# Routing: centring moved into the weights, tiles split on TensorE, and the last quarter's gates chosen in the next stage

### Which function is being tuned?

```python
def _layernorm(x, axis=-1, eps=1e-05):
    m = jnp.mean(x, axis=axis, keepdims=True)
    v = jnp.var(x, axis=axis, keepdims=True)
    return (x - m) / jnp.sqrt(v + eps)
...
h = h + _L0_attn_ref(_layernorm(h), L0_attn_c)
h = h + _L0_ffn_ref(_layernorm(h), router_w, w1, b1, w2, b2)   # 8 experts, top 2
...
logits = tokens @ router_w.T
probs = jax.nn.softmax(logits, axis=-1)
rw, re = jax.lax.top_k(probs, 2)
rw = rw / jnp.maximum(rw.sum(-1, keepdims=True), 1e-12)
combine = zeros((N, E)).at[arange(N)[:, None], re].set(rw)
out = tokens
for e in range(E):
    y = jax.nn.gelu(tokens @ w1[e] + b1[e], approximate=False) @ w2[e] + b2[e]
    out = out + combine[:, e:e + 1] * y
```

### Which lines change?

The mean is no longer subtracted from the tile: the variance comes from the sum and the sum of squares of the raw tile, and the matrix I - 1/64 is multiplied into the up weights, the router's weights and the residual's identity. The squares no longer wait for the centred tile. ScalarE copies the turned tile out twice, rounded and in full; the logits come from the full copy alone. TensorE subtracts the rounded copy inside the accumulator (a product with minus the identity, added to the transposes), and ScalarE copies that out as the low part. The gates lie in DRAM as whole rows by group, so a quarter takes 4 stores instead of 16, and a group's gates 2 loads instead of 1. The fourth quarter's choice, turn and stores move into groups 0 to 3 of `experts`. Warm-up: 8 products at the end of `route` and 6 in `experts`, where there were 16.

```diff
+                def moments(t):
+                    q = t % 2
+                    if t >= 2:
+                        dve.wait_ge(normed, t - 1)
+                    nc.vector.tensor_reduce(total[q][:, :], group(t), axis=AX_X, op=ALU.add).then_inc(summed, 1)
+                    dve.wait_ge(summed, t + 1)
+                    nc.vector.scalar_tensor_tensor(out=mean_square[q][:, :], in0=total[q][:, :], scalar=-1.0 / D,
+                                                   in1=total[q][:, :], op0=ALU.mult,
+                                                   op1=ALU.mult).then_inc(mean_squared, 1)
+                    dve.wait_ge(squared, t + 1)
+                    nc.vector.tensor_reduce(power[q][:, :], halves(square[q][:, :], RB), axis=AX_X,
+                                            op=ALU.add).then_inc(power_ready, 1)
...
                 for t in range(NRG + 1):
                     if t < NRG:
-                        if t >= 2:
-                            dve.wait_ge(L.normed, t - 1)
-                        norm_centre(nc, dve, L, group(t), t, t % 2)
-                    if t + 1 < NRG:
-                        norm_sum(nc, dve, L, group(t + 1), (t + 1) % 2)
-                    if t >= 2:
-                        rest(t - 2)
+                        moments(t)
...
-                rest(NRG - 1)
-                take_top(NQ - 1)
-                take_next(NQ - 1)
-                rest_gates(NQ - 2)
-                weigh(NQ - 1)
-                rest_gates(NQ - 1)
+                choice_low(nc, dve, C, NQ - 2, ps_gates[NQ % 2][:, 0:2 * T])
...
                 def copy_turned(t):
+                    q = t % 2
                     act.wait_ge(turned, t + 1)
                     if t >= 2:
+                        act.wait_ge(stored[q], 64 * (t // 2))
+                    nc.scalar.activation(high[q][:, :], ps_turn[q][:, 0:PAIRS * T], ACT.Copy).then_inc(copied, 1)
+                    if t >= 2:
                         act.wait_ge(scored, t - 1)
...
+                    nc.scalar.activation(full[q][:, :], ps_turn[q][:, 0:PAIRS * T], ACT.Copy).then_inc(full_copied, 1)
+
+                def copy_rest(t):
+                    q = t % 2
+                    act.wait_ge(deducted, t + 1)
+                    nc.scalar.activation(low[q][:, :], ps_turn[q][:, 0:PAIRS * T], ACT.Copy).then_inc(rested, 1)
...
                 for t in range(NRG):
-                    norm_rstd(nc, pool, L, P["norm_consts"], t, t % 2)
+                    q = t % 2
+                    pool.wait_ge(mean_squared, t + 1)
+                    nc.gpsimd.tensor_tensor(mean_square[q][:, :], mean_square[q][:, :], P["norm_consts"][1][:, 0:RB],
+                                            ALU.add).then_inc(variance_ready, 1)
+                    pool.wait_ge(power_ready, t + 1)
+                    pool.wait_ge(variance_ready, 2 * t + 1)
+                    nc.gpsimd.tensor_tensor(variance[q][:, :], power[q][:, :], mean_square[q][:, :],
+                                            ALU.add).then_inc(variance_ready, 1)
+                    pool.wait_ge(variance_ready, 2 * t + 2)
+                    nc.gpsimd.tensor_tensor(rstd[q][:, :], variance[q][:, :], P["norm_consts"][0][:, 0:RB],
+                                            ALU.pow).then_inc(rstd_ready, 1)
...
+                def deduct(t):
+                    pe.wait_ge(copied, t + 1)
+                    pe.wait_ge(full_copied, t + 1)
+                    nc.tensor.matmul(ps_turn[t % 2][:, 0:PAIRS * T], minus[:, :], high[t % 2][:, :], start=False,
+                                     stop=True, skip_group_check=True).then_inc(deducted, 1)
...
                     for m in range(PAIRS):
-                        for part in (high, low):
-                            last = nc.tensor.matmul(at[:, m], part[t % 2][:, m * T:(m + 1) * T].bitcast(F32),
-                                                    P["router"][:, :], start=part is high, stop=part is low)
+                        last = nc.tensor.matmul(at[:, m], full[t % 2][:, m * T:(m + 1) * T], router[:, :],
+                                                start=True, stop=True)
...
                 for t in range(NRG + 1):
                     if t < NRG:
                         turn(t)
...
+                    if t >= 1:
+                        deduct(t - 1)
+                        score(t - 1)
...
+                for _ in range(WARM_UP):
+                    nc.tensor.matmul(ps_logit[0][:, :], P["up_high"][:, 0:128], P["up_high"][:, :], start=True, stop=True)
...
         RUN = (-2, NG + 3, 6, NG - 3)
-        WARM_UP = 16
+        WARM_UP = 6
...
                     for c in range(CH):
+                        if c == CH // 2 and edge == 3:
+                            pe.wait_ge(updated, 1)
+                            choice_turn(nc, pe, C, P, LAST, late_gates)
...
+                    if edge == 0:
+                        choice_top(nc, dve, C, P, LAST, P["last_logits"][:, :])
+                    if edge == 1:
+                        choice_next(nc, dve, C, P, LAST)
+                    if edge == 2:
+                        choice_weigh(nc, dve, C, LAST)
```

More of the change, by code:

```diff
@@ L26 @@
 RING = 4
-WEIGHT_LOADS = 18
+WEIGHT_LOADS = 19
 HID = 256
@@ L500, in _, with __init__, wide, narrow @@
                                             ALU.add).then_inc(added, 1)
+STEPS = 14
+GAP = 7
+QB = 32
+class Choice:
+    def __init__(self, sb, sem, tag):
+        def wide(name):
+            return sb(f"{tag}_{name}", [T, QB * NE], F32)
+        def narrow(name):
+            return sb(f"{tag}_{name}", [T, QB], F32)
+        self.below, self.ties, self.first, self.second = (wide(n) for n in ("below_top", "ties", "first", "second"))
+        self.top, self.rank_top, self.gap, self.warp = (narrow(n) for n in ("top", "rank_top", "gap", "gap_tanh"))
+        self.weight = [narrow(f"weight{i}") for i in range(2)]
+        self.half = sb(f"{tag}_one_half", [T, 1], F32)
+        self.gates = [sb(f"{tag}_gates{i}", [T, NE * QB], F32) for i in range(2)]
+        self.high, self.low = ([sb(f"{tag}_gates_{n}{i}", [128, 2 * T], F32R) for i in range(2)]
+                               for n in ("high", "low"))
+        self.half_set = sem(f"{tag}_half_set")
+        self.step_done = sem(f"{tag}_gate_step")
+        self.gap_warped = sem(f"{tag}_gap_warped")
+        self.weighed = sem(f"{tag}_gates_weighed")
+        self.turned = sem(f"{tag}_gates_turned")
+        self.copied = sem(f"{tag}_gates_copied")
+        self.rested = sem(f"{tag}_gates_rested")
@@ new lines, in by_expert, with choice_step, choice_first @@
+def by_expert(t):
+    return t[:, :].rearrange("p (b e) -> p b e", e=NE)
+def choice_step(dve, C, k, n, ins):
+    ins.then_inc(C.step_done, 1)
+    dve.wait_ge(C.step_done, k * STEPS + n)
+def choice_first(nc, dve, C, P, k, n, out):
+    choice_step(dve, C, k, n, nc.vector.scalar_tensor_tensor(
+        out=by_expert(C.ties), in0=by_expert(C.below), scalar=0.0,
+        in1=P["rank"][:, :].unsqueeze(1).to_broadcast([T, QB, NE]), op0=ALU.is_ge, op1=ALU.mult))
+    choice_step(dve, C, k, n + 1, nc.vector.tensor_reduce(C.rank_top[:, :], by_expert(C.ties), axis=AX_X, op=ALU.max))
+    choice_step(dve, C, k, n + 2, nc.vector.tensor_tensor(by_expert(out), by_expert(C.ties), over(C.rank_top[:, :], NE),
+                                                          ALU.is_equal))
@@ new lines, in choice_top, with choice_next @@
+def choice_top(nc, dve, C, P, k, logits):
+    at = logits.rearrange("p (b e) -> p b e", e=NE)
+    choice_step(dve, C, k, 1, nc.vector.tensor_reduce(C.top[:, :], at, axis=AX_X, op=ALU.max))
+    choice_step(dve, C, k, 2, nc.vector.tensor_tensor(by_expert(C.below), at, over(C.top[:, :], NE), ALU.subtract))
+    choice_first(nc, dve, C, P, k, 3, C.first)
+def choice_next(nc, dve, C, P, k):
+    choice_step(dve, C, k, 6, nc.vector.scalar_tensor_tensor(out=C.below[:, :], in0=C.first[:, :], scalar=NEVER,
+                                                             in1=C.below[:, :], op0=ALU.mult, op1=ALU.add))
+    choice_step(dve, C, k, GAP, nc.vector.tensor_reduce(C.gap[:, :], by_expert(C.below), axis=AX_X, op=ALU.max))
+    choice_step(dve, C, k, 8, nc.vector.tensor_tensor(by_expert(C.below), by_expert(C.below), over(C.gap[:, :], NE),
+                                                      ALU.subtract))
+    choice_first(nc, dve, C, P, k, 9, C.second)
@@ new lines, in choice_weights, with choice_weigh @@
+def choice_weights(nc, act, C, k):
+    act.wait_ge(C.step_done, k * STEPS + GAP)
+    nc.scalar.activation(C.warp[:, :], C.gap[:, :], ACT.Tanh, scale=0.5).then_inc(C.gap_warped, 1)
+    act.wait_ge(C.gap_warped, k + 1)
+    for sign, to in ((-0.5, C.weight[0]), (0.5, C.weight[1])):
+        nc.scalar.activation(to[:, :], C.warp[:, :], ACT.Identity, scale=sign, bias=C.half[:, 0:1]).then_inc(C.weighed, 1)
+def choice_weigh(nc, dve, C, k):
+    dve.wait_ge(C.weighed, 2 * (k + 1))
```

(105 more changed lines are left out.)

153 lines of the change are left out of this document (78 added, 75 removed).

### What did one profiled run look like?

The page is one execution under the profiler, slowest core; times in us unless marked ns, Lnnn a source line. Parts: engine busy times, 40 slices in busy tenths (PEclk is TensorE's granted clock), DMA queues, the critical chain, the costliest instruction groups (busy, mean ns, idle before and its releaser), DMA issues. The chain is left out here.

```text
span 891.0 us, 20099 instructions
## 1 busy us (share of the span) xinstructions
PE 795.2 (89%) x5744; PEld 590.0 (66%) x5744; DVE 596.9 (67%) x1469; ACT 456.1 (51%) x1060; POOL 228.2 (26%) x328
## 2 busy tenths in 40 slices
PE   6988656649999997499999999999997999999997
PEld 3668655538888885245444444544546999999996
DVE  1886888537888887155555555555554878888886
ACT  4870222126666664255555655556555555556563
POOL 3441754201222223501111111111111222323232
PEclk9999555569999999599999999999997999999999
DMA  9900333300112112322222122222210111111111
GB/s 183 200 7 1 72 71 81 82 20 19 46 45 50 45 45 59 93 58 72 63 66 67 53 75 58 68 64 54 69 26 14 29 28 35 26 35 26 35 26 36
DMA packets 109808, 49.09 MB, mean 55 GB/s; under 512 B 93607, under 2 KB 108923, under 8 KB 109772
## 3 DMA queue, kind: packets, MB, share of 16 engines
q1 hardware_dynamic: 108788, 48.45, 23.8%
q10 hardware_dynamic: 696, 0.18, 0.1%
q0 software_dynamic: 288, 0.02, 0.0%
HBM read 28.94 MB, written 13.37 MB: 47 GB/s over the span
## 5 line engine op out<-in xcount | busy, mean ns | idle before, releaser
L104 POOL TENSOR_TENSOR ln_variance<-ln_power,norm_consts 96x4 f32<-96x4 f32 (+1 forms) x80 | 25.1, 314 | 405.7 <-DVE ln_power L98 405.6
L1256 ACT ACTIVATE attn<-at_scores 96x768 f32<-96x768 f32 x128 | 96.4, 802 | 38.3 <-PE at_scores L1180 38.3
L1294 DVE COPY xm<-at_xm 128x384 f32<-128x384 f32 x64 | 35.7, 558 | 106.1 <-PE at_xm L1166 106.1
L1180 PE MATMUL at_scores<-xm,x_scored 64*96 64x384 f32 x512 | 99.9, 509 | 3.4 <-issue 2.7
L107 POOL TENSOR_TENSOR ln_rstd<-ln_variance,norm_consts 96x4 f32<-96x4 f32 (+1 forms) x80 | 96.6, 1207 | 6.3
L1187 PE MATMUL at_ax<-attn,x_tokens 96*64 96x384 f32 x512 | 95.3, 493 | 0.0
L1298 DVE COPY attn_x<-at_ax 128x384 f32<-128x384 f32 x128 | 70.7, 555 | 34.6 <-PE at_ax L1187 31.2
L1023 DVE TENSOR_TENSOR gated<-hidden,ex_gate 128x384 f32<-128x384 f32 x128 | 69.2, 551 | 33.5 <-ACT hidden L991 21.8
L1495 PE MATMUL la_y<-down_low,hidden_high 128*128 128x256 f32 (+1 forms) x384 | 82.6, 296 | 0.0
L1495 PE MATMUL la_y<-down_high,hidden_high 128*128 128x256 f32 (+1 forms) x384 | 78.0, 285 | 1.7 <-DVE chosen_output L1636 1.7
L1495 PE MATMUL la_y<-down_high,hidden_low 128*128 128x256 f32 (+1 forms) x384 | 77.4, 283 | 0.0
(11 more groups left out here) (163 smaller groups left out, 1761.3 us busy)
## 6 DMA issues: line engine op xcount, KB each, us to landing
x_projected<-xt_dram SPq DMA_DIRECT2D x64, 96.0 KB, 2.4
x_scored<-xt_dram SPq DMA_DIRECT2D x64, 96.0 KB, 2.4
image<-in_x SPq DMA_DIRECT2D x8, 441.0 KB
xs<-ln_high SPq DMA_DIRECT2D x32, 96.0 KB, 2.3
xs<-ln_low SPq DMA_DIRECT2D x32, 96.0 KB, 2.3
xn_dram<-ln_out SPq DMA_DIRECT2D x32, 96.0 KB, 1.7
xt_dram<-ln_turned SPq DMA_DIRECT2D x64, 48.0 KB, 2.0
x_tokens<-xn_dram SPq DMA_DIRECT2D x32, 96.0 KB, 2.1
```

The source lines that it names most:

```text
L1180: last = nc.tensor.matmul(ps_s[b % 2][0:T, bank(s)], x[q][side(s), b * T:(b + 1) * T], mv, start=True, stop=True)
L1256: nc.scalar.activation(attn[b][:, :].rearrange("p (s n) -> p s n", s=2), ps_s[b % 2][0:T, :].rearrange("p (s n) -> p s n", s=2)[:, :, 0:CH ...
L1294: nc.vector.tensor_copy(m[q][:, k * GT:(k + 1) * GT], ps_m[:, bank(0)]).then_inc(even_copied, 1)
```

### What were the times without the change?

| | us |
|---|---|
| median of 3 runs | 895.45 (892.0 to 895.65) |
| profiled execution, its own time | 892.77 |
| its span | 891.0 |
| first instruction of `route` on VectorE | 88.11 |
| first instruction of `experts` on TensorE | 191.31 |

### What happened to the run time?

The edit saved 2.4% of the run time.

The changed kernel takes 872.25 us (median of 4, 871.14 to 874.18) against 894.35 us on the same chips; the ratio is 0.9758, with a 95% interval of 0.9729 to 0.9787. The profiled execution took 871.14 us, its span is 869.3 us. The first two lines are from the head of the page of after.

A forecast was written before the change was run, and what follows sets the result against it. VectorE was taken to bound most of routing, GpSimd next. The experts starting 27 us sooner, plus perhaps 1 us from warm-up, less 3 and 2 us charged there, gave about 23 us net: 872 us, range 863 to 883.

The forecast's parts named there:

- main step: Routing: taking the centring pass and the low part off VectorE removes 19.9 us, last scaling near 155 us instead of 170.
- The sum behind it: Whole kernel: next stage 27 us sooner, warm-up perhaps 1 us, less 3 and 2 us in the experts; net about 23 us.
- VectorE's removed passes: Routing, VectorE: centring (16 times 0.686 us) and low part (16 times 0.558 us) go, 19.9 us less work.
- GpSimd as the next limit: Routing: GpSimd's power and two additions cost about 3.1 us a tile, so tiles without a choice fall only from 3.5.
- The last scaling: End of routing's tiles on VectorE: the last tile is scaled near 155 us instead of 170.
- The tail: Routing after the last scaling: about 9 us instead of 20, since the last choice and its stores leave it.
- The warm-up: TensorE before the experts: fewer warm-up products (16 took 5.82 us) give perhaps 1 us.
- The danger named in the forecast: Expert stage: shorter warm-up leaves TensorE at half clock, kernel ends near 905 us; chance of slower 0.03.
- The charge for the experts: Expert stage: 3 us for the last choice in its first four groups, 2 us for TensorE waiting for the late turn.

### Why was the prediction right in the total and wrong in its main step?

The time was forecast as 872 us and is 872.25. The sum behind it held in its direction and in its end, by errors that cancel; that it fits so closely is luck.

**The main cause.** The kernel is 22 us faster because routing hands over to the experts 20.8 us sooner (82.4 instead of 103.2 us after its start): the last tile is scaled 13.9 us sooner, and the tail behind it is 6.9 us shorter. To that the short warm-up adds 3.1 us (first expert product 2.6 instead of 5.7 us after the stage's start), and the experts give back 3.2 us; 13.9 + 6.9 + 3.1 - 3.2 = 20.7 us, which is how much sooner attention starts. The rest, about 1 us, lies behind that point and was not traced. Of the 13.9 us, 9.0 stay when both removed passes are put back on VectorE: they come from VectorE's wait for the rounded copy of the turned tile, which fell from 10.3 to 1.9 us. Only 4.9 come from the passes.

**VectorE's removed passes (forecast: 19.9 us less work, some 15 us on the path).** This is the step that failed. VectorE's busy time up to the last scaling fell by 15.0 us, from 67.3 to 52.2, but the time in which it was not busy stayed at 14.8 and 15.9 us. With both passes put back on VectorE, and the rest of the change kept but for the product and the copy that had made the low part, its load was the old one (68.0 us) and the kernel took 873.3 us, 1 us more than without them; the last tile was scaled 73.1 us after routing's start, still 9 us before the old 82.0. With the low part alone (what is left of the turned tile when its rounded copy is taken off) put back, the kernel took 871.2 us. Both times lie within the scatter of the changed kernel's own runs, 871.1 to 874.2 us.

**What ended the waits.** Before, VectorE waited 10.3 us for the rounded copy of the turned tile up to the last scaling. The centred tile released ScalarE's square at 98.34 us, and the copy, whose tile was turned by about 98.5, ran behind it at 98.88; VectorE took the low part at 99.38 after 0.47 us of waiting, and so in most tiles. Squares of the raw tile need no centring and run out of the way. With both passes put back, and with them the low part ahead of the squares' sum on VectorE, the logits from the rounded and the low part, and the last quarter's choice in routing, the kernel still took 884.5 us, and VectorE waited only 1.5 us for that copy. With one more thing put back, that the squares wait for VectorE's pass, it took 899.0 us, and VectorE waited 16.5 us, 1.07 us in a tile without a choice. That shows the mechanism. Its share in the change is known only by difference, since that last kernel released the squares later than the old one did: between the old kernel and the one with the four things put back, 8.8 us of this wait ended, and 82.0 - 77.2 = 4.8 us are left of it at the last scaling. Against it stand 2.1 us more work on VectorE (69.3 against 67.3 us) and 3.0 us of a new wait, for the gates' copy; smaller waits make up the rest.

That new wait is the change's own: it turns the gates on TensorE behind the logits' products, where the old kernel turned them ahead. With both passes back, 8 products a tile instead of 4 brought the last scaling 3.1 us later for that reason. So making the logits from one full copy repairs what the new order costs, and no run shows it to be a part of the gain.

The Trainium skill (Perfetto Trace Analysis, section Tensor Engine Instruction (MATMUL, LD_WEIGHTS)) says that ScalarE's execution is strictly first in, first out; the square ahead of a copy that was ready agrees.

**GpSimd as the next limit (forecast: 3.1 us a tile).** It was not: VectorE waited 1.6 us for it in all, and its power took 1.66 us in the changed kernel, not the 2.02 of before. From 100.4 to 126.1 us the rounded copies came every 4.3 us, set by a chain that the forecast put at nothing: a rounded copy waits until the low part of the tile before the last is stored, and the change makes that part later, on ScalarE behind the next tile's copies. ScalarE waited 26.2 us for these stores. With three buffers instead of two for the rounded and the low part the kernel took 864.7 us, the last tile was scaled at 61.6 us instead of 68.1, and VectorE waited only 1.9 us for GpSimd. That is where the passes' gain went: the relief of VectorE turned into this wait. Without it the passes are worth 11.4 us (61.6 against the 73.1 with both put back, where no copy waits for a store either), which is nearer to the 15 of the forecast. The last scaling, forecast near 155 us, came at 156.35, because the ended waits, which the forecast did not count, made up for what the stores took.

**The tail (forecast: about 9 us instead of 20).** It is 14.3 us instead of 21.2, the old tail by the forecast's own rows (191.31 - 170.11). Moving the choice and its stores out was rightly named, but the last tile's rounded copy waited 3.8 us for a store, and the logits came behind it. What ends the tail is SyncE, which issues stores without a gap from 162.22 to 170.10 us; with three buffers, where no copy waits, the tail is still 12.6 us. For that reason the move alone is worth little here: with the choice put back into routing the kernel took 873.2 us, 1 us more, within the scatter. Where no copy waits for a store it is worth more: of two kernels with the passes and the double products on the old engines, the one with the choice in routing had a tail of 17.9 us, the other 10.8, and the expert stage gave 2.3 of these 7.1 us back. What is left to the old 21.2 us, 3.3 us, is put down to the sixteen small stores, which is not shown: they were not put back by themselves, and in the kernel with the choice in routing TensorE's eight warm-up products, not the stores, ended last (at 184.19 us, the experts starting at 184.49).

**The warm-up (forecast: 1 us).** It gave 3.1 us. The granted clock was 0.50 in routing, that is 1.2 GHz, and 1.00, that is 2.4 GHz, in the stretch from 175 us; the first expert product took 0.52 us and the one at 174.39 us 0.34. The danger named in the forecast, a long time at the half clock in the expert stage, did not come.

**The charge for the experts (forecast: 5 us).** The stage from its first product to attention's grew from 169.8 to 173.0 us, 3.2 us. VectorE's choice fell into its idle time as said; TensorE waited 1.6 us once for the gates.

### What carries over to other kernels?

Before passes are counted off the busiest engine, ask what its idle time between them waits for: here 15 us of work went and 16 us of waiting stayed, and a queue entry on an engine that is mostly idle, a square ahead of a copy, cost 8.8 us of waiting, where the two passes gave 4.9 us until a third buffer came. When a step moves to another engine and is made later there, follow its buffer to the store and back to the next writer; two buffers that never waited before became the limit, and a third gave 7.6 us. Parts of a change that gain little alone (the late choice, 1 us) can be worth some 5 us once another wait is gone, so undo them on more than one base.

### What did the runs show that was not expected?

GpSimd's power over 96 x 8 values took 2.02 us in the mean before, 1.66 after, and 1.92 in the kernel with both passes and the double products back, with the same shape and operation; spans on GpSimd are rough, and what sets its time was not settled.

A matching sum proved nothing. With both passes back the last tile was scaled at 73.1 us; the delays of two separate edits on that kernel, 5.7 us (the low part ahead of the squares' sum) and 3.1 us (the logits from both parts), brought this to 81.9, all but the old 82.0. Both together gave 77.2: in the first the low part had waited for the second, full copy, and with the logits from both parts that copy is not made.
